# A twelve-stage transformer kernel: TensorE's products that nobody reads are taken out of four stage tails

## The chip, the core and the metric

The kernel is written for one core of a Trainium2 chip. The core has a matrix engine (TensorE; PE in the profile, its weight loads PEld), a vector engine (VectorE; DVE), an engine for functions of single elements (ScalarE; ACT), a general engine (GpSimd; POOL) and one that issues transfers (SyncE; SP). Each works through its own list of instructions, and they wait for each other by semaphores. TensorE writes its results to eight banks of PSUM. Its clock has two levels, 1.2 and 2.4 GHz; the profile calls them 0.5 and 1.0 of the granted clock. The metric is the time of one execution on the device in microseconds (us).

## What is computed

Four layers stand one after the other. Each is a half feed-forward step, an attention, and the same feed-forward step once more, always on a layer-normed x of 2048 tokens (4 batches of 512) by 128 columns:

```python
x = x + 0.5 * ffn(layernorm(x))
x = x + attn(layernorm(x))
x = x + 0.5 * ffn(layernorm(x))
```

Layer 0 has three linear maps with a tanh and a gated linear attention. Layer 1 has a mixture of eight experts, of which each token takes the best one, and an attention of 16 heads. Layer 2 has a mixture of eight experts with the best two per token, and a differential attention (two softmaxes, one subtracted from the other with a weight, then a norm per head and an output projection). Layer 3 has a mixture of eight small gated experts with the best two, and a second kind of differential attention. In every mixture the router's scores are a product of the layer-normed x with a 128 x 8 matrix.

## The kernel before

The program is twelve stages in a row: `ffn0`, `gla`, `ffn0`, `moe(1)`, `attention1`, `moe(1)`, `moe(2)`, `diff_attention(2)`, `moe(2)`, `ffn3`, `diff_attention(3)`, `ffn3`. Each stage is one block: every engine has its list for it, written out by hand, and the next block begins for all engines when all are at the end of this one. x stays on the chip (`X`, 16 tiles of 128 tokens; 4 tiles are a batch).

A mixture `moe` routes on VectorE, stores the layer-normed rows, gathers them by expert with indirect transfers, runs two matrix products per tile, scatters the results to memory (`y`) and, at its end, reads them back batch by batch (`N`, and `m_YB` for the second expert) and adds them into X on VectorE (L1519, L1521, L1525). A differential attention works through head groups (scores, exp, values); at its end VectorE normalizes the output of the last batch, TensorE projects it with `WO` (L2176, `project_out`), and VectorE adds it to X (L2448, L2452).

When the stage that follows is a mixture (`self.routes`), the tail of a stage also computes that mixture's router scores on TensorE, in `score_ahead`: for each batch it waits for X (`fresh`), transposes its four tiles (L355), ScalarE copies them out of PSUM (L368, `nT`), and four products with the router's matrix follow (L345), those of a batch behind the transposes of the next. All operands are float32; the profile records such a product as two instructions. This holds for two mixture tails (the second `moe(1)` and the second `moe(2)`) and for both differential attentions.

These four tails are called A (704 to 724 us of the profiled span, the second `moe(1)`), B (1260 to 1272, the first differential attention), C (1410 to 1434, the second `moe(2)`) and D (1722 to 1738, the second differential attention). In them TensorE also has products whose results are read by nobody. They multiply constants, in bf16, 128x128 by 128x512, into a PSUM bank that is not in use. The mixture has its own small function for it with `OHS` as the moving operand (L1237), the attentions use the method of the class (L333):

```python
def unread(self, pe, bank, n):
    for _ in range(n):
        pe.matmul(self.banks[bank].rearrange("p (m t) -> p m t", t=P), self.UPTOB[:],
                  self.identb[:].unsqueeze(1).broadcast_to([P, 4, P]), start=True, stop=True)
```

They stand between TensorE's waits: in a mixture 12, 10 and 6 of them around the waits for the scatters and for the first batch that is read back; in the first differential attention 4, 6, 3 and 5 around three waits for VectorE's normalization (`post`); in the second 3 ahead of the last batch's projection and 6 behind it.

Of the kernel before, what the change touches and what calls it, by code (L numbers as in the profile page):

```python
# [126 lines left out]
class Kernel:  # L127
# [890 lines left out]
    def moe(self, kind, half):  # L1018
# [107 lines left out]
        with nc.Block() as block:  # L1126
# [60 lines left out]
            def _(pe):  # L1187
# [47 lines left out]
                def unread(bank, n):  # L1235
                    for _ in range(n):
                        pe.matmul(banks[bank], self.identb[:], OHS[:, 0:4, :].rearrange("p m t -> p (m t)"),  # L1237
                                  start=True, stop=True)
# [40 lines left out]
                    if one and r in (2, 4, 6, 8):  # L1279
                        bias((2, 4, 6, 8).index(r))  # L1280
                if self.routes:
                    unread(3, 12)
                    for i in range(OUT_FLIGHT):
                        pe.wait_ge(scattered[i].sem, scattered[i].at(16 * len(range(i, T, OUT_FLIGHT))))
                    unread(3, 10)
                    pe.wait_ge(back[0].sem, back[0].at(16 * K))
                    unread(3, 6)
                self.score_ahead(pe, fresh)

            @block.scalar  # L1290
# [550 lines left out]
    def diff_attention(self, kind):  # L1841
# [177 lines left out]
        with nc.Block() as block:  # L2019
# [44 lines left out]
            def _(pe):  # L2064
# [90 lines left out]
                def turn_rows(b):  # L2155
                    if b == 0:
                        pe.wait_ge(S["reduced"].sem, S["reduced"].at(PK * items))
                    pe.wait_ge(S["post"].sem, S["post"].at(6 * b + 4))
                    out = banks[b if b + 1 < B else 4]
                    for j in range(TB):  # L2160
                        last = pe.transpose(out[:, j * P:(j + 1) * P], ON[:, b * TB + j, :], self.ident[:])
                    last.then_inc(turned.sem, 1)

                def project_out(b):
                    if kind == 2:
                        if b == 0:
                            pe.wait_ge(S["reduced"].sem, S["reduced"].at(PK * items))
                        pe.wait_ge(ready.sem, ready.at(b + 1))
                    else:
                        if b == 0:  # L2170
                            pe.wait_ge(S["weighed"].sem, S["weighed"].at(1))
                        pe.wait_ge(copied.sem, copied.at(b + 1))
                    if b + 1 == B:
                        pe.wait_ge(fresh.sem, fresh.at(1))
                    for j in range(TB):
                        last = pe.matmul(OUT[b][:, j * P:(j + 1) * P], ONT[:, b * L + j * P:b * L + (j + 1) * P],  # L2176
                                         WO[:], start=True, stop=True)
                    last.then_inc(proj.sem, 1)
# [54 lines left out]
                if kind == 3:  # L2233
                    pe.wait_ge(fresh.sem, fresh.at(B - 1))
                    self.score_ahead(pe, fresh, range(B - 1))
                    turn_rows(B - 1)
                    self.unread(pe, 5, 3)
                    project_out(B - 1)
                    self.unread(pe, 5, 6)
                    self.score_ahead(pe, fresh, range(B - 1, B))  # L2240
                else:
                    self.unread(pe, 4, 4)
                    pe.wait_ge(S["post"].sem, S["post"].at(6 * B - 3))
                    self.unread(pe, 4, 6)
                    pe.wait_ge(S["post"].sem, S["post"].at(6 * B - 1))
                    self.unread(pe, 4, 3)
                    pe.wait_ge(S["post"].sem, S["post"].at(6 * B))
                    self.unread(pe, 4, 5)
                    self.score_ahead(pe, fresh, range(1))
                    project_out(B - 1)  # L2250
                    self.score_ahead(pe, fresh, range(1, B))
# [806 lines left out]
```

## Time and profile before

| what | us |
|---|---|
| three timed runs | 1802.89, 1796.3, 1796.78 |
| their median | 1796.78 |
| the profiled execution | 1804.26 |
| span of that execution, first to last instruction | 1802.4 |
| TensorE busy in the span | 1488.7 (83%) |
| VectorE busy | 1071.7 (59%) |
| ScalarE busy | 1014.0 (56%) |

The profile is of one execution. Busy shares are averages over twelve stages with different limits; TensorE's mean granted clock over the span is 0.894.

### The profile page before, as it was taken

To read this page: it belongs to the slowest core of one execution; us is meant where nothing else is said; L and a number is where in the kernel's file an instruction comes from. 1 tells how busy PE (TensorE), PEld (TensorE's weight loads), DVE (VectorE), ACT (ScalarE), POOL (GpSimd) and SP (SyncE) were. 2 spreads that over 40 slices of the span, in tenths; PEclk is the share of its full clock that TensorE was granted. 3 is DMA by queue.
4 is the path that set the end of the run, shared out by engine and by line. 5 is a ranking of instruction groups with operands and counts; after the bars stand their busy time and mean duration, and the time that the engine had idled before them with its cause. 6 is when DMAs were issued, how large, how long until landed. Compare 5 with 4: busy or idle time off the path is not lost. (4 is left out here: it accounts for less than half of the span.)

```text
span 1802.4 us, 28355 instructions
## 1 busy us (share of the span) xinstructions
PE 1488.7 (83%) x8915; PEld 798.6 (44%) x8973; DVE 1071.7 (59%) x2685; ACT 1014.0 (56%) x2329; POOL 341.0 (19%) x474
## 2 busy tenths in 40 slices
PE   4796667999999869388399999998578896999889
PEld 4355563555555558378222222222367543222245
DVE  6577442333333444511689999995711466999656
ACT  3455454444544445344359898987344343888833
POOL 1231330000000033435122202010335200122100
PEclk8797687999999979599669999999689897999979
DMA  2003114130200133301412122102101303333000
GB/s 78 6 1 129 40 58 128 27 71 1 71 1 0 30 91 95 99 26 36 116 44 68 36 48 64 39 1 94 42 27 41 102 6 90 82 83 83 1 1 24
DMA packets 75068, 93.67 MB, mean 52 GB/s; under 512 B 11200, under 2 KB 61504, under 8 KB 74544
## 3 DMA queue, kind: packets, MB, share of 16 engines
q1 hardware_dynamic: 66832, 76.81, 15.1%
q0 software_dynamic: 6144, 12.60, 2.4%
q10 hardware_dynamic: 1952, 2.49, 0.6%
q8 instruction: 76, 1.25, 0.3%
q14 instruction: 64, 0.52, 0.1%
HBM read 57.16 MB, written 34.70 MB: 51 GB/s over the span
## 5 line engine op out<-in xcount | busy, mean ns | idle before, releaser
L2381 DVE TENSOR_REDUCE MAXI<-psum 128x1 f32<-128x512 f32 x768 | 473.1, 683 | 37.2 <-PE psum L2102 33.1
L2270 ACT ACTIVATE BIG<-psum 128x512 f32<-128x512 f32 x768 | 410.9, 608 | 62.1 <-PE psum L2123 55.6
L2102 PE MATMUL psum<-KM,QS 64*128 64x512 bf16 x768 | 255.7, 403 | 41.2 <-DVE MAXI L2381 25.2
L2867 ACT ACTIVATE BIG<-psum 128x512 f32<-128x512 f32 x256 | 149.1, 598 | 171.3 <-PE psum L2797 171.3
L2805 PE MATMUL psum<-BIG,N 128*128 128x512 f32 x512 | 238.1, 608 | 0.0
L2123 PE MATMUL psum<-QM,KM 64*128 64x512 bf16 x768 | 234.2, 387 | 2.2 <-DVE REST L2371 1.9
L2133 PE MATMUL psum<-BIG,VST 128*32 128x512 f32 x1536 | 205.3, 607 | 4.9 <-ACT OT L2284 4.2
L1487 DVE SCALAR_TENSOR_TENSOR m_Y<-psum,m_MASK,m_Y 128x128 f32 x124 | 43.5, 351 | 198.8 <-PE psum L1222 115.8
L2102 PEld LDWEIGHTS psum<-KM,QS 64*128 64x128 bf16 x768 | 56.9, 94 | 223.5 <-DVE MAXI L2381 194.9
L2920 DVE COPY OT<-psum 128x512 f32<-128x512 f32 x64 | 44.3, 692 | 186.6 <-PE psum L2805 186.6
L1222 PE MATMUL psum<-BIG,m_H 128*128 x992 | 140.3, 288 | 11.5 <-ACT m_H L1327 11.1
L2805 PEld LDWEIGHTS psum<-BIG,N 128*128 128x128 f32 x512 | 93.0, 191 | 119.4 <-issue 119.0
L1222 PEld LDWEIGHTS psum<-BIG,m_H 128*128 128x128 f32 x992 | 128.4, 202 | 13.9 <-issue 13.4
L1170 POOL DMA_INDIRECT y<-m_Y,m_ROWS x96 | 93.7, 976 | 165.1 <-DVE m_Y L1487 155.6
L1327 ACT ACTIVATE m_H<-psum 128x512 f32<-128x512 f32 x78 | 46.3, 594 | 126.6 <-PE psum L1205 78.2
L1162 POOL DMA_INDIRECT m_XG<-rows,m_ROWS x96 | 93.2, 971 | 80.9 <-DVE m_ROWS L1415 52.9
L1205 PE MATMUL psum<-m_XR,m_W 128*128 x624 | 99.3, 307 | 6.0 <-issue 4.2
L1308 ACT ACTIVATE m_W<-BIG 128x512 f32 x124 | 78.6, 634 | 42.7 <-DVE m_PLACE L1429 38.9
L2123 PEld LDWEIGHTS psum<-QM,KM 64*128 64x128 bf16 x768 | 57.0, 93 | 96.3 <-ACT BIG L2270 83.0
L2545 POOL CAST NM<-MAXI 128x16 bf16<-128x16 f32 x48 | 12.2, 254 | 431.2 <-DVE MAXI L2381 431.2
L1205 PEld LDWEIGHTS psum<-m_XR,m_W 128*128 128x128 f32 x624 | 86.3, 213 | 14.7 <-issue 11.8
L2816 PEld LDWEIGHTS psum<-WL,OT 128*128 128x128 f32 x512 | 67.2, 191 | 30.2 <-issue 30.1
(350 smaller groups left out, 2173.5 us busy)
## 6 DMA issues: line engine op xcount, KB each, us to landing
BIG<-in_w_dram SPq DMA_DIRECT2D x24, 512.0 KB
parts<-PART SPq DMA_DIRECT2D x24, 384.0 KB, 2.6
parts<-PART SPq DMA_DIRECT2D x24, 256.0 KB, 2.4
rows<-N SPq DMA_DIRECT2D x16, 256.0 KB, 2.7
N<-y SPq DMA_DIRECT2D x16, 256.0 KB, 4.3
QS<-parts SPq DMA_DIRECT2D x32, 128.0 KB, 3.9
QS<-parts SPq DMA_DIRECT2D x14, 256.0 KB, 5.9
parts<-PART SPq DMA_DIRECT2D x24, 128.0 KB, 2.0
```

What stands on the lines that cost most here:

```text
L1162: pool.indirect_dma_start(XG[:, r % AHEAD, :], None, rows_dram, bass.IndirectOffsetOnAxis(ap=ROWS[:, 0, r:r + 1].bitcast(U32), axis=0)).th ...
L1170: pool.indirect_dma_start(y_dram, bass.IndirectOffsetOnAxis(ap=ROWS[:, 1, r:r + 1].bitcast(U32), axis=0), Y[:, r, :], None).then_inc(scatt ...
L1205: last = pe.matmul(up_banks[r % len(up_banks)][:, it * P:(it + 1) * P], W[:, r % DEEP, it * P:(it + 1) * P], x, start=True, stop=True)
L1222: last = pe.matmul(down_at(r), H[:, r % HS, it * P:(it + 1) * P], DOWN[:, bass.ds(e, 1), it * P:(it + 1) * P].rearrange("p e n -> p (e n)" ...
L1308: act.activation(W[:, r % DEEP, :], UP[:, bass.ds(e, 1), :].rearrange("p e n -> p (e n)"), ACT.Copy).then_inc(S["copied"].sem, 1)
L2102: last = pe.matmul(peaks_at(PK * n + i)[:, k, :], QS[r, buf, g, qt * P:(qt + 1) * P], KM[r, buf, g, m, :], start=True, stop=True)
L2123: pe.matmul(bank_of(("score", n, i)), KM[r, buf, g, m, kt * P:(kt + 1) * P], QM[r, n % 2, MAPS[at] // slots, :], start=True, stop=True).th ...
L2133: last = pe.matmul(banks[4][32 * j:32 * j + 32, :], VST[:, n % 2, c, j // 2, :], EX[:, n % 2, c, j, :], start=c == 0 and n % GROUP == 0, s ...
L2270: act.activation(EX[:, n % 2, kt, MAPS[j], :], bank_of(("score", n, i)), ACT.Exp, scale=SM_SCALE).then_inc(S["exp"].sem, 1)
L2381: dve.tensor_reduce(MAXI[:, n % 2, qt, columns], peaks_at(PK * n + i), AX, ALU.max, negate=True).then_inc(S["reduced"].sem, 1)
L2805: last = pe.matmul(banks[4 + j], N[:, n // per_b * TB + kt, :], EX[:, n % 2, kt, j, :], start=kt == 0, stop=kt == TB - 1)
L2867: act.activation(EX[:, n % 2, kt, j, :], bank_of(("score", n, i)), ACT.Exp, scale=SM_SCALE, accum_out=SUMS[:, n % 2, j, kt:kt + 1]).then_i ...
```

## The change

All calls of both `unread` functions are removed; the waits around them stay, and so does the order of everything else. No engine but TensorE has any other instruction than before.

```diff
--- before.py
+++ after.py
@@ -1279,12 +1279,9 @@
                     if one and r in (2, 4, 6, 8):
                         bias((2, 4, 6, 8).index(r))
                 if self.routes:
-                    unread(3, 12)
                     for i in range(OUT_FLIGHT):
                         pe.wait_ge(scattered[i].sem, scattered[i].at(16 * len(range(i, T, OUT_FLIGHT))))
-                    unread(3, 10)
                     pe.wait_ge(back[0].sem, back[0].at(16 * K))
-                    unread(3, 6)
                 self.score_ahead(pe, fresh)
 
             @block.scalar
@@ -2234,18 +2231,12 @@
                     pe.wait_ge(fresh.sem, fresh.at(B - 1))
                     self.score_ahead(pe, fresh, range(B - 1))
                     turn_rows(B - 1)
-                    self.unread(pe, 5, 3)
                     project_out(B - 1)
-                    self.unread(pe, 5, 6)
                     self.score_ahead(pe, fresh, range(B - 1, B))
                 else:
-                    self.unread(pe, 4, 4)
                     pe.wait_ge(S["post"].sem, S["post"].at(6 * B - 3))
-                    self.unread(pe, 4, 6)
                     pe.wait_ge(S["post"].sem, S["post"].at(6 * B - 1))
-                    self.unread(pe, 4, 3)
                     pe.wait_ge(S["post"].sem, S["post"].at(6 * B))
-                    self.unread(pe, 4, 5)
                     self.score_ahead(pe, fresh, range(1))
                     project_out(B - 1)
                     self.score_ahead(pe, fresh, range(1, B))
```

In all 83 products go: 28 in each of the two mixture tails, 18 in the tail of the first differential attention, 9 in that of the second. The functions themselves remain in the file and are not called.

## Rows read from the trace of the kernel before

**Rows 1.** The page: its span, and TensorE's granted clock in 40 slices, in tenths.
```profile
span 1802.4 us, 28355 instructions
...
PEclk8797687999999979599669999999689897999979
```

**Rows 2.** Groups by line: line engine op names shapes xcount | busy us, mean ns | idle.
```profile
L1237 PE MATMUL psum<-m_OHS,identb 128*128 128x512 bf16 x54 | 12.7, 380 | 5.6 <-DMA y<-m_Y,m_ROWS 2.2 <-DMA N<-y 2.0 <-DMA m_YB<-y 1.3
...
L333 PE MATMUL psum<-identb,UPTOB 128*128 128x512 bf16 x27 | 7.5, 413 | 0.3 <-DVE TMP L2400 0.3
```

**Rows 3.** Windows: stretch length, busy (x) of PE PEld DVE ACT POOL, PEclk, DMA, GB/s.
```profile
703.90:712.09 8.19, 4.96 (x22) 1.93 (x22) 0.35 (x1) 0.00 (x0) 1.94 (x2) 1.00 0.46 137
713.36:723.66 10.30, 10.30 (x49) 9.90 (x47) 5.74 (x36) 2.39 (x4) 0.00 (x0) 0.50 0.00 1
715.17:723.66 8.49, 8.49 (x41) 8.39 (x40) 3.93 (x29) 1.79 (x3) 0.00 (x0) 0.50 0.00 0
1260.62:1265.50 4.88, 4.29 (x18) 1.32 (x16) 4.71 (x8) 0.26 (x1) 1.71 (x1) 1.00 0.14 53
1265.50:1272.40 6.90, 6.58 (x56) 6.25 (x56) 6.87 (x40) 2.39 (x4) 0.00 (x0) 1.00 0.00 0
1723.87:1730.00 6.13, 6.13 (x29) 5.90 (x30) 5.77 (x17) 1.19 (x2) 0.00 (x0) 0.50 0.00 0
1735.22:1737.62 2.40, 2.40 (x21) 2.31 (x20) 2.37 (x21) 0.60 (x1) 0.00 (x0) 1.00 0.00 0
```

**Rows 4.** Timeline of tail A: start us, us, engine line op [idle before <-releaser].
```profile
704.06 2.54 PE L1237 MATMUL psum<-m_OHS,identb 128*128 128x512 bf16 x11
...
712.09 1.54 PE L1237 MATMUL psum<-m_OHS,identb 128*128 128x512 bf16 x6 [2.01 <-DMA N<-y]
712.14 1.42 DVE L1521 TENSOR_TENSOR X<-N,X 128x512 f32<-128x512 f32 x2 [7.51 <-DMA N<-y]
...
713.42 1.92 PE L355 MATMUL psum<-ident,X 128*128 128x128 f32 x8
...
723.96 0.22 ACT L417 ACTIVATE rs<-rs 128x16 f32<-128x16 f32 x1 [2.88 <-PEq L1126]
```

**Rows 5.** Timeline of tail B, the same columns.
```profile
1257.70 2.92 PE L2176 MATMUL psum<-WO,V 128*128 128x128 f32 x24
...
1264.83 0.63 DVE L2452 TENSOR_TENSOR X<-psum,X 128x512 f32<-128x512 f32 x1
...
1265.51 0.66 PE L355 MATMUL psum<-ident,X 128*128 128x128 f32 x4 [0.33 <-DVE X L2452]
...
1272.79 0.22 ACT L417 ACTIVATE rs<-rs 128x16 f32<-128x16 f32 x1 [1.50 <-PEq L2019]
```

**Rows 6.** Timeline of TensorE at the start of tail D's first transposes.
```profile
1723.87 1.54 PE L355 MATMUL psum<-ident,X 128*128 128x128 f32 x6 [2.29 <-DVE X L2448]
```

**Rows 7.** Timeline of tail C, the same columns.
```profile
1420.36 0.66 PE L355 MATMUL psum<-ident,X 128*128 128x128 f32 x4 [0.71 <-DVE X L1525]
...
1422.48 0.57 ACT L368 ACTIVATE nT<-psum 128x512 f32<-128x512 f32 x1
...
1430.33 3.42 PE L345 MATMUL psum<-centred,nT 128*128 128x8 f32 x16
```

**Rows 8.** Timeline of tail D and the start of the last stage.
```profile
1730.73 1.49 PE L333 MATMUL psum<-identb,UPTOB 128*128 128x512 bf16 x3
1730.98 0.60 ACT L2289 ACTIVATE V<-psum 128x512 f32<-128x512 f32 x1 [4.51 <-PE psum L2161]
...
1734.04 1.13 DVE L2448 SCALAR_TENSOR_TENSOR X<-psum,RM,X 128x128 f32<-128x128 f32 x4 [2.10 <-PE psum L2176]
...
1738.03 3.67 PE L1634 MATMUL psum<-nT,f3w 128*128 128x512 f32 x8 [0.41 <-PEq L2019]
...
1746.06 1.88 PE L1640 MATMUL psum<-identb,f3parts 128*24 128x128 bf16 x16 [4.36 <-DVE f3parts L1776]
```

**Rows 9.** Timeline of the earlier ffn3 stage, the same operation as the last row.
```profile
1442.28 1.06 PE L1640 MATMUL psum<-identb,f3parts 128*24 128x128 bf16 x16
```

## The prediction

> **What bounds the kernel now.** The kernel is twelve stages one after the other, and the edits sit in the last 10 to 20 us of four of them. So the page comes first, to see whether one engine bounds the whole. TensorE's clock line has most slices near full speed, but the ones that hold or follow the four tails (slices 17, 29, 32 and 39 of 40) stand at 5, 6, 8 and 7 tenths [rows 1]: there the clock moves. The chain of waits on the page reaches back only into the last stage and says nothing of the tails. For them I read the groups by line (how many of these products there are), then the windows (which clock was granted where), then the timeline of each tail (what each instruction waits for).
>
> The groups show 81 records for the 83 products that the program issues (56 of L1237, 27 of L333; two records are missing): 12.7 and 7.5 us of TensorE [rows 2]. These 20 us are no estimate of a gain, as the products stand where TensorE waits for others. What matters is, for each tail, whether TensorE's own work sets the end of the stage, whether one of these products stood in front of real work, and which clock the real work got before and gets after. The tails are taken in order of time, A to D.
>
> **The price of the clock.** The real work of a tail is score_ahead: for each of four batches, four transposes and four router products in float32, the latter recorded as two instructions each, every one with its own weight load. At the low level (0.50, so 1.2 GHz) 40 loads take 8.49 us in A, 0.212 us apiece; at the full level (1.00, 2.4 GHz) 20 take 2.40 us in D, 0.120 us apiece [rows 3]. Each such instruction costs 0.092 us more at the low level, wherever TensorE is what the others wait for.
>
> **Tail A (704 to 724 us).** Twenty-eight products go. TensorE sets the end: its last product ends at 723.66, and ScalarE's first instruction of the next stage, L417 at 723.96, waits for TensorE's sequencer at the end of the block [rows 3, 4]. The clock was low from 713.36 to that end although the products were there [rows 3]. Without them TensorE is idle from about 704 until X arrives, so it is low here after as well, and the clock costs nothing. But the last six products start at 712.09 and run 1.54 us, while batch 0 of X is ready half way through DVE's pair that begins at 712.14 and takes 1.42, that is at 712.85; the first transpose comes at 713.42 [rows 4]. Without the six it can start at about 712.9. From 715.17 on TensorE has no gap, so a chain that starts 0.5 us earlier ends 0.5 us earlier: **-0.5 us**. Bounds: 0, if batch 1 holds the chain at 715.17, and -0.6, if the start follows X at once.
>
> **Tail B (1260 to 1272 us).** Eighteen products go, and here they held the clock: they fill 4.29 of the 4.88 us between the projection, which ends at 1260.62, and batch 0 of X, at 1.00 throughout [rows 3, 5]. No real work was behind them: the first transpose, at 1265.50, waits for DVE's X, which ends at 1265.46 [rows 5]. Without them TensorE stands idle for 4.9 us. One place of the trace answers to this: in D TensorE had nothing to do for 2.29 us before 1723.87, and from there on it worked at 0.50 through 6.13 us of just such transposes and scores [rows 3, 6]. So I take the clock as low when X arrives, and low to the end. Between 1265.50 and 1272.40 lie 56 loads (16 of transposes, 8 of the projection L2176, 32 of scores): 56 x 0.212 = 11.9 us, which ends at 1277.4 in place of 1272.4. **+5.0 us**, and all of it shows, since L417 comes 0.39 us after TensorE's end here too [rows 5]. Bounds: 0, if the clock holds; +5.2 (56 x 0.092), if the short gaps of the stretch stay too.
>
> A rule of the Trainium skill speaks against the change here: the page "TensorE: Matmul & The Clock Gate", section "Why this matters for your kernels", advises against leaving TensorE idle between bursts of products in mid-kernel, since its clock then falls to the lower level. The trace agrees in D (2.29 us idle, then 0.50). By that rule alone every filled gap was worth a full clock, and the sum would be that of the second rival below; by the rows, A had lost the clock with its products in place.
>
> **Tail C (1410 to 1434 us).** Twenty-eight products go. The first four transposes go from 0.66 us to 0.85 (four at 0.212), but they start at 1420.36 and ScalarE, which scales rows until then, takes them only at 1422.48: 1.3 us of cover [rows 7]. With that cover gone it would cost 0.2. The last sixteen score instructions take 3.42 us, the low level already, before the change [rows 7]. **0**, bounds 0 and +0.2.
>
> **Tail D (1722 to 1738 us).** Nine products go. The first three stood in the way: ScalarE has copied the rows at 1731.58 (1730.98 and 0.60), while the three run from 1730.73 for 1.49 us, to 1732.22. The projection behind them can now start at 1731.65 and, at 0.212 each, its eight instructions end at 1733.35. DVE then adds, 1.13 us from 1734.04 before; now X is ready at about 1734.65 and not 1735.17: 0.55 us earlier [rows 8]. The other six, with the projection, brought the clock back: it was 0.50 until 1730 and 1.00 in the last 2.40 us [rows 3]. Without them these last 20 instructions cost 20 x 0.212 = 4.24 us, 1.84 more. **+1.3 us** together. Bounds: -0.5 (the clock comes back with the projection alone) and +1.9 (no earlier start). The next stage's first eight instructions, at 1738.03 for 3.67 us, then start at the low level; but L1640, which TensorE does next, comes at 1746.06, when DVE has done its routing [rows 8], and moves along with the stage. That covers them even at twice their time; without the cover they would cost up to 3.7. If their later run keeps the clock up until the sixteen L1640, these take 1.06 us as in the stage of that kind before, and not 1.88 [rows 8, 9]: a gain of 0.8 that I leave out of the sum and keep for the range.
>
> **Sum.** -0.5 + 5.0 + 0 + 1.3 = **+5.8 us**. The profiled execution took 1804.26 us (span 1802.4), so it would take 1810.1. It lies 7.5 us above the median of the three timed runs, which differ by 6.6 us among themselves; I carry the difference over to that median: 1796.78 + 5.8 = 1802.6 us, or 0.32% more. About 0.5% (9.0 us) is what a measurement of this kernel can tell from no change, so the likeliest reading is no change, a little up.
>
> **Rivals.**
> *The clock comes back inside B.* The projection stands between the transposes there, and in D a projection, with the nine products around it, brought the clock back. If it returns after the first 16 instructions (3.4 us at 0.212, at 1268.9), the other 40 take 4.8 us and end at 1273.7, or some 1274.5 if it falls again at the end. B then costs about 2.1, the sum is +2.9 and the time 1799.7. Against it: 6.13 us of transposes and scores in D stayed at 0.50 [rows 3].
>
> *Slower by more than half a per cent: in the timed runs the products hold the clock in A.* The trace is one execution, and in it the clock fell at 713.36, just as the real work began [rows 3]. In one in which it falls only after the scores, the 48 instructions from 713.42 take 48 x 0.120 = 5.8 us and end near 719.2, 3.9 us before the 723.15 that they reach without the products. A is then +3.9 in place of -0.5, the sum +10.2 and the time 1807.0. It decides at one point: the clock at about 713 us before the change. For it: executions before differ by just such amounts, and until 712.09 the clock was 1.00 [rows 3]. Against it: the profile. The skill's rule, named above, leads here.
>
> *The change does not do what it says: the clock holds through B's gap without the products.* Then -0.5 + 0 + 0 + 1.3 = +0.8: 1797.6, or 1796.8 with the gain at L1640. For it: in A a gap of 2.01 us lay within a stretch at 1.00 [rows 3, 4]. Against it: the fall in D after 2.29 us [rows 6].
>
> **How the numbers follow.** The forecast 0.50; the clock back in B 0.21; A held 0.22; nothing 0.07. Each case also carries a spread: once a tail ends elsewhere, every later change of the clock can come a little earlier or later, and the times before already differ by 6.6 us. I allow 3 us for it at either end: 1799.7 down to 1796.7 and 1807.0 up to 1810. That is the range; it leaves out half of the last case and the outer part of the second rival, some 0.15 in all. Slower by over 0.5% (above 1805.8): two thirds of A held, and a fifth of the forecast, 0.25. Faster by over 0.5% (below 1787.8) is in none of the cases, only in their spread: 0.03. The rest, 0.72, is no change.
>
> **What would show it.** B decides: after the projection an idle stretch of some 4.9 us, then 0.50, and the last sixteen scores in 3.4 us rather than 1.9. In A the first transpose should follow X within 0.1 us. In C the last sixteen take 3.4 us as before. In D the projection follows ScalarE's copy at once, and the last 20 instructions take 4.2 us. The forecast is wrong if B shows 1.00 throughout, if the runs of before had the clock in A, or if shifts of the clock in the stages between outweigh 6 us.

## The result, and the profile after

| | before | after |
|---|---|---|
| median of 14 timed runs, us | 1798.12 | 1806.82 |
| lowest and highest, us | 1795.19, 1802.89 | 1801.68, 1813.18 |
| profiled execution, us (span) | 1804.26 (1802.4) | 1808.43 (1806.6) |

The ratio of after to before is 1.0051, with a 95% interval of [1.0037, 1.0066]: slower by 0.51%, 8.7 us by the medians. The forecast was 1802.6 us, +5.8. The measured time lies inside its range and at the edge of what the text counted as no change; the sum of the likeliest case is too small, and it is nearest to that of the second rival (+10.2 us, 1807.0). That the two times agree within 0.2 us is luck: the rival's was added to 1796.78, and the median before is now 1798.12; in the differences 1.5 us are left.

The page of the kernel after: the span, the busy time of the engines, and the granted clock in 40 slices.

```profile
span 1806.6 us, 28195 instructions
...
PE 1477.4 (82%) x8834; PEld 797.6 (44%) x8890; DVE 1071.6 (59%) x2685; ACT 1014.3 (56%) x2329; POOL 341.8 (19%) x474
...
PEclk7697787999999968599679999999688696999969
```

TensorE is busy 11.3 us less than before and the kernel is slower. The windows of the tails that answer to [rows 3] (stretch, length, busy time and count of PE, PEld, DVE, ACT and POOL, granted clock, DMA share, GB/s):

```profile
713.18:723.35 10.17, 10.17 (x48) 9.84 (x48) 6.34 (x36) 2.39 (x4) 0.00 (x0) 0.50 0.12 35
1258.56:1263.55 4.99, 0.01 (x1) 0.03 (x1) 4.82 (x9) 0.26 (x1) 1.70 (x1) 0.77 0.13 51
1263.55:1268.03 4.48, 4.48 (x21) 4.29 (x22) 4.48 (x21) 1.19 (x2) 0.00 (x0) 0.50 0.01 4
1263.55:1272.40 8.85, 8.85 (x56) 8.64 (x56) 6.87 (x40) 2.39 (x4) 0.00 (x0) 0.69 0.01 2
1736.73:1741.06 4.33, 4.33 (x20) 4.24 (x20) 2.48 (x21) 0.60 (x1) 0.00 (x0) 0.50 0.00 0
```

In A the 48 instructions run at 0.50 in 10.17 us. In B TensorE has nothing to do for the 4.99 us ahead of X; its clock falls in them (0.77 on average), the work starts at 0.50, and from 1268.03 on part of it runs at the full level again: 0.69 over 56 instructions that took 6.90 us at 1.00 [rows 3]. In D the last twenty take 4.33 us at 0.50 in place of 2.40. The same tails in the timelines (start, length, engine, line, operation, idle time before and what ended it; line numbers behind the edits are up to 9 lower here). A, to be read beside [rows 4]:

```profile
712.34 0.69 DVE L1518 TENSOR_TENSOR X<-N,X 128x512 f32<-128x512 f32 x1 [5.94 <-DMA N<-y]
...
713.18 1.94 PE L355 MATMUL psum<-ident,X 128*128 128x128 f32 x8 [7.41 <-DVE X L1518]
...
720.02 3.42 PE L345 MATMUL psum<-centred,nT 128*128 128x8 f32 x16
...
723.74 0.22 ACT L417 ACTIVATE rs<-rs 128x16 f32<-128x16 f32 x1 [2.88 <-PEq L1126]
```

X of batch 0 is done at 713.03 (712.34 and 0.69), the first transpose follows 0.15 us later and not 0.6, and the next stage's L417 comes 10.71 us after X; before it was 11.13 (712.83 to 723.96). B, beside [rows 5]:

```profile
1262.78 0.63 DVE L2443 TENSOR_TENSOR X<-psum,X 128x512 f32<-128x512 f32 x1
...
1263.55 1.08 PE L355 MATMUL psum<-ident,X 128*128 128x128 f32 x4 [4.99 <-DVE X L2443]
...
1270.14 2.34 PE L345 MATMUL psum<-centred,nT 128*128 128x8 f32 x16
...
1272.78 0.22 ACT L417 ACTIVATE rs<-rs 128x16 f32<-128x16 f32 x1 [1.84 <-PEq L2016]
```

From X (1263.41) to L417 it is 9.37 us, against 7.33 before: +2.0. D, beside [rows 8]:

```profile
1732.72 0.60 ACT L2280 ACTIVATE V<-psum 128x512 f32<-128x512 f32 x1 [4.21 <-PE psum L2158]
...
1733.37 2.07 PE L2173 MATMUL psum<-WO,V 128*128 128x128 f32 x8 [0.69 <-ACT V L2280]
...
1735.55 1.13 DVE L2439 SCALAR_TENSOR_TENSOR X<-psum,RM,X 128x128 f32<-128x128 f32 x4 [1.88 <-PE psum L2173]
...
1737.64 3.42 PE L345 MATMUL psum<-centred,nT 128*128 128x8 f32 x16
...
1741.36 0.22 ACT L417 ACTIVATE rs<-rs 128x16 f32<-128x16 f32 x1 [2.88 <-PEq L2016]
```

The projection starts 0.05 us behind ScalarE's copy, as forecast (0.43 before), but takes 2.07 us. From TensorE's transposes of the last rows on, the end of the stage comes after 9.77 us, against 8.16 before: +1.6.

By these two profiles alone the parts that the change touches come to -0.4 (A), +2.0 (B), -0.5 (C, from X to L417: 13.75 before, 13.24 after) and +1.6 (D): 2.7 us, where the spans differ by 4.2 and the medians by 8.7. The rest lies outside these parts, where the instructions are the same. The stretch from L417 behind C to X in D took 3.8 us more after than before (293.6 and 289.8), and over the thirteen profiles of this case it goes from 289.8 to 295.1. Each profile is one execution, and one pair of them can't account for the time. How the executions differ is what the experiments had to find.

### The profile page after: what moved, and what is told of

Its sections match the earlier page's. It is cut to its first block and busy times, and to the rows that moved or that the text cites. A ratio compares the mean times of both kernels' runs of the same rounds, so it can differ in the third digit from the quotient of the medians.

```text
span 1806.6 us, 28195 instructions
## 1 busy us (share of the span) xinstructions
PE 1477.4 (82%) x8834; PEld 797.6 (44%) x8890; DVE 1071.6 (59%) x2685; ACT 1014.3 (56%) x2329; POOL 341.8 (19%) x474
## 5 line engine op out<-in xcount | busy, mean ns | idle before, releaser
L1222 PE MATMUL psum<-BIG,m_H 128*128 x992 | 140.7, 289 | 11.3 <-ACT m_H L1324 9.7
L1322 ACT ACTIVATE m_H<-psum,m_B 128x128 f32<-128x128 f32 x184 | 52.6, 370 | 49.7 <-PE psum L1205 24.7
```

Source lines behind the costliest of these rows:

```text
L1222: last = pe.matmul(down_at(r), H[:, r % HS, it * P:(it + 1) * P], DOWN[:, bass.ds(e, 1), it * P:(it + 1) * P].rearrange("p e n -> p (e n)" ...
```

## The experiments

A number recurs below: from the end of DVE's X of batch 0 (in D of the third batch, for which TensorE waits there) to the start of L417 in the next stage, read from each kernel's own timeline, as above. It is called the length of a tail. A kernel that leaves a tail as it was gives one more profile of that tail.

**Each tail by itself: A.** Only the products of tail A go (`one` is true in the mixture of layer 1, so in A, and false in C).

```diff
-                    unread(3, 12)
+                    unread(3, 12 if not one else 0)
...
-                    unread(3, 10)
+                    unread(3, 10 if not one else 0)
...
-                    unread(3, 6)
+                    unread(3, 6 if not one else 0)
```

> Only tail A loses its 28 products; B, C and D keep theirs. The forecast (the clock is low in A either way, and the last six products are in the way) expects -0.5 us against the kernel before, a ratio near 0.9997, and in the trace the low clock from the first transpose on and 10.7 us from X (batch 0) to the next stage. The rival (in most executions the products hold the clock in A) expects about +3.9 us, 1.002, with the same trace here, since without the products both have the low clock; it is the time, and the tail A of the kernels that keep it, that tell.

Measured: 1.0015 [1.0003, 1.0027], 1802.08 us against 1799.21. Slower, by 2.7 us; the forecast's -0.5 is outside the interval. Tail A is 10.71 long, at the low level:

```profile
714.37:724.54 10.17, 10.17 (x48) 9.80 (x48) 6.23 (x36) 2.39 (x4) 0.00 (x0) 0.50 0.11 31
```

**Only B.**

```diff
-                    self.unread(pe, 4, 4)
...
-                    self.unread(pe, 4, 6)
...
-                    self.unread(pe, 4, 3)
...
-                    self.unread(pe, 4, 5)
```

> Only tail B loses its 18 products. The forecast expects +5.0 us (1.0028), and 11.9 us for the 56 instructions behind X at 0.50 throughout. The rival (the clock comes back after the projection, as in the one profile of the changed kernel) expects about +2.1 us (1.0012) and 9.3 us from X to the next stage with a change from 0.50 to 1.00 in between. If it is now one and now the other, the mean lies between, 1.0012 to 1.0028. Tail A keeps its products: the forecast expects 11.1 us from X to the next stage there, the rival on A some 7 us.

Measured: 1.0007 [0.9991, 1.0023], 1799.69 against 1799.21. The time does not separate the theories. Its windows do more. The first is tail A, with all of its products in place, and the second is tail B without:

```profile
713.32:719.10 5.78, 5.53 (x49) 5.28 (x47) 5.71 (x36) 2.28 (x4) 0.00 (x0) 1.00 0.01 2
1258.32:1270.10 11.78, 11.78 (x56) 11.59 (x56) 6.87 (x40) 2.39 (x4) 0.00 (x0) 0.50 0.01 1
```

B is low throughout and 12.37 long, 5.0 more than before: the forecast's case, which the profile of the changed kernel had not shown. And A is at 1.00 here, which is called held below: the transposes and scores take 5.78 us, and the tail is 6.73 long, not 11.13. What the profile of before showed of A is not what this execution did with the same instructions.

**Only C.**

```diff
-                    unread(3, 12)
+                    unread(3, 12 if one else 0)
```

and the same for the 10 and the 6.

> Only tail C loses its 28 products. The forecast expects 0 (0.9995 to 1.0005): ScalarE takes the first transposes late anyway, and the last sixteen router instructions run at the low level with and without them. A rival theory that the products of C still help the stage behind it (ffn3, whose first products ran partly at the low level in both profiles) expects +1 to +2.5 us (1.0006 to 1.0014). Tails A and B keep their products and give one more look at each.

Measured: 0.9998 [0.9984, 1.0012], 1798.17 against 1799.21. No difference seen, as forecast, within some 2.5 us. Tail A, again with its products, and tail C without:

```profile
712.58:718.40 5.82, 5.57 (x49) 5.28 (x47) 5.72 (x36) 2.28 (x4) 0.00 (x0) 1.00 0.01 3
1411.40:1424.30 12.90, 10.51 (x48) 9.92 (x48) 10.39 (x42) 5.99 (x16) 0.00 (x0) 0.50 0.25 67
```

A is held a second time (6.74), and C is 13.50 long, between the lengths with products in the other traces (12.65 to 13.75).

**Only D.**

```diff
-                    self.unread(pe, 5, 3)
...
-                    self.unread(pe, 5, 6)
```

> Only tail D loses its 9 products. The forecast, corrected by the changed kernel's profile, expects +1.6 us (1.0009): the last twenty instructions at 0.50 in 4.3 us in place of 2.40, and a projection that starts 0.4 us earlier behind ScalarE's copy. The rival (the clock returns with the projection alone) expects -0.5 us. Tails A, B and C keep theirs: the time from X to the next stage in A is about 11.1 us if the clock falls there before X as in the first profile, about 7 if the products held it.

Measured: 1.0012 [0.9996, 1.0027], 1800.92 against 1799.21: unclear, on the side of the forecast. The windows of D (without) and A (with):

```profile
1719.12:1728.90 9.78, 7.48 (x60) 6.72 (x60) 9.44 (x43) 2.97 (x6) 0.00 (x0) 1.00 0.00 0
714.80:720.50 5.70, 5.45 (x49) 5.21 (x47) 5.66 (x36) 2.28 (x4) 0.00 (x0) 1.00 0.00 1
```

And TensorE's timeline at the start of D, to be read beside [rows 6]:

```profile
1719.12 1.09 PE L355 MATMUL psum<-ident,X 128*128 128x128 f32 x8 [2.29 <-DVE X L2446]
```

In this execution D kept the full clock without any product (10.21 long), and A with its products a third time (6.73). D's clock changes from execution to execution by itself: with its products D was 14.19, 14.19, 10.22, 12.85, 14.20 and 10.22 long in six traces. The idle stretch of 2.29 us ahead of its first transposes, which no removed product fills, stands in eleven of the thirteen traces of this case; behind it these transposes ran at 0.50 in six of them (1723.87 in [rows 6] is one) and at 1.00 in five, as here. Compared at the same course of the clock, D is 10.21 without its products and 10.22 with them where the clock is full throughout, and 15.81 without (two later traces) and 14.19 or 14.20 with where it is low at the first transposes: nothing in the one course, +1.6 us in the other.

**Is it the clock, or the presence of the products?** All 83 stay in the list, with 8 columns in place of 512.

```diff
-            pe.matmul(self.banks[bank].rearrange("p (m t) -> p m t", t=P), self.UPTOB[:],
-                      self.identb[:].unsqueeze(1).broadcast_to([P, 4, P]), start=True, stop=True)
+            pe.matmul(self.banks[bank][:, 0:E], self.UPTOB[:], self.identb[:, 0:E], start=True, stop=True)
...
-                        pe.matmul(banks[bank], self.identb[:], OHS[:, 0:4, :].rearrange("p m t -> p (m t)"),
-                                  start=True, stop=True)
+                        pe.matmul(banks[bank][:, 0:E], self.identb[:], OHS[:, 0, 0:E], start=True, stop=True)
```

> All 83 products stay, in the same places of TensorE's list, but each has 8 columns in place of 512, so they keep TensorE busy for hardly any time. If the clock is what the products gave, this kernel behaves like the changed one: a ratio of 1.003 to 1.006 against the kernel before, the low clock in A (10.7 us from X to the next stage) and B at 9.4 to 12.4 us. If it is their mere presence (their place in the list, the fetching of code, the spacing of the waits), it behaves like the kernel before: 0.9985 to 1.0015, A mostly at 6.7 and B at 7.3.

Measured: 1.0043 [1.0022, 1.0064], 1808.96 against 1799.33. It behaves like the changed kernel, though every instruction is there. Tails A and B:

```profile
715.14:725.34 10.20, 10.20 (x48) 9.94 (x48) 6.22 (x36) 2.39 (x4) 0.00 (x0) 0.50 0.01 2
1266.48:1277.70 11.22, 10.91 (x56) 10.62 (x56) 6.96 (x40) 2.39 (x4) 0.00 (x0) 0.58 0.00 0
```

A is low (10.65 long; 48 instructions in 10.20 us are 0.212 apiece, the price of the low level), B mostly low (11.61). So it is TensorE's work in the products, and with it the clock, and neither their place in the list of instructions nor the waits.

**Without the gap in A.** The second batch of A's products grows from 10 to 19, and the last six go.

```diff
-                    unread(3, 10)
+                    unread(3, 19 if one else 10)
...
-                    unread(3, 6)
+                    unread(3, 0 if one else 6)
```

> Only tail A changes: the second batch of products grows from 10 to 19, so that it reaches almost to X, and the last six go. The theory of the clock (A held in most executions, lost in some because of the 2 us gap ahead of the last six) expects the full clock in A in every execution and no product in the way: about 6.2 us from X to the next stage in place of 6.7 (held) or 11.1 (lost), 1 to 2 us less than before on average, a ratio of 0.9989 to 0.9995. The forecast's step on A (the clock is low there whatever the products do) expects the last sixteen at 3.4 us and a gain of 0.5 us at most.

Measured: 1.0004 [0.9988, 1.0019], 1800.47 against 1799.33: no gain seen. TensorE's timeline, and two windows:

```profile
708.48 4.26 PE L1237 MATMUL psum<-m_OHS,identb 128*128 128x512 bf16 x19 [1.17 <-DMA y<-m_Y,m_ROWS]
713.05 1.25 PE L355 MATMUL psum<-ident,X 128*128 128x128 f32 x8 [0.31 <-DVE X L1521]
...
717.14 3.18 PE L345 MATMUL psum<-centred,nT 128*128 128x8 f32 x16
```

```profile
707.00:713.00 6.00, 4.57 (x21) 1.77 (x19) 0.79 (x2) 0.00 (x0) 0.07 (x1) 1.00 0.52 154
...
717.00:718.00 1.00, 1.00 (x9) 1.00 (x8) 1.00 (x9) 0.60 (x1) 0.00 (x0) 0.71 0.00 0
```

The clock is full until X and over the transposes, which start 0.15 us behind it, as wanted. But it falls within the last sixteen scores (0.71 in that microsecond; 3.18 us in place of 1.91), and the tail is 7.72 long, 1.0 more than the 6.73 of a tail with the six. A second profile with the same A, that of the kernel under "Products where the clock falls, first try", has it 7.84 long. The six that stand in the way also keep the clock up over the work behind them.

**Only the last six of A.**

```diff
-                    unread(3, 6)
+                    unread(3, 0 if one else 6)
```

> Only the last six products of A go; the 12 and the 10 stay. The forecast's step expects the first transpose 0.5 us earlier behind X and -0.5 us in all. The theory that these six hold the clock over the transposes expects that it falls before or at the first transposes here, A at 10.7 us like the kernel without any, and +2 to +3 us on average (1.001 to 1.002). If the first 22 alone hold it as well, A is at about 6.2 and the ratio 0.9995.

Measured: 1.0017 [1.0002, 1.0031], 1802.3 against 1799.33. As much as without all 28. Two microseconds of its tail A:

```profile
714.00:715.00 1.00, 0.98 (x7) 0.74 (x7) 1.00 (x5) 0.91 (x2) 0.00 (x0) 1.00 0.36 102
715.00:716.00 1.00, 1.00 (x7) 1.00 (x7) 1.00 (x5) 0.29 (x1) 0.00 (x0) 0.50 0.00 0
```

The first transposes are full, the rest is low; the tail is 9.98 long. So A needs these six; whether they would hold the clock without the other 22 was not tried.

**The complement: A put back into the changed kernel.** The edit of the first experiment, the other way round, on the kernel after.

```diff
+                    unread(3, 12 if one else 0)
...
+                    unread(3, 10 if one else 0)
...
+                    unread(3, 6 if one else 0)
```

> The changed kernel with the products of A put back; B, C and D stay without. If A is worth 2.7 us, as its removal alone measured, this kernel lies 2.7 us below the changed one: a ratio against the kernel before of 1.003 to 1.004, with A mostly at 6.7 us and B at 9.4 to 12.4. The forecast's step on A expects 0.5 us above the changed kernel, 1.0054.

Measured: 1.0036 [1.0023, 1.0049], 1804.61 against 1798.64. From 1.0051 that is 0.0015 less, the same 2.7 us as by A's removal alone, though this difference is uncertain by about 0.002. Tails A (with) and B (without):

```profile
715.33:721.11 5.78, 5.53 (x49) 5.28 (x47) 5.73 (x36) 2.28 (x4) 0.00 (x0) 1.00 0.01 2
1260.62:1272.46 11.84, 11.84 (x56) 11.64 (x56) 6.88 (x40) 2.39 (x4) 0.00 (x0) 0.50 0.00 1
```

A is held a fourth time (6.73); B is low a second time, with 11.84 us for the 56 instructions, and 12.38 long.

**B put back into the changed kernel.** The four lines of the second experiment return to the kernel after.

```diff
+                    self.unread(pe, 4, 4)
...
+                    self.unread(pe, 4, 6)
...
+                    self.unread(pe, 4, 3)
...
+                    self.unread(pe, 4, 5)
```

> The changed kernel with the products of B put back; A, C and D stay without. If B costs 5.0 us, as forecast, the ratio against the kernel before is about 1.0023 (8.7 less 5.0, that is 3.7 us); if it costs 2 us (the clock comes back), 1.0037; if only 1.3 us, as its removal alone measured, 1.0041. B at 7.3 us and A at 10.7 from X to the next stage.

Measured: 1.0016 [1.0003, 1.003], 1802.97 against 1798.64. From 1.0051 that is 0.0035 less, or 6.3 us for B this way and 1.3 the other. Each of the two is uncertain by about 0.0015 to 0.002; their middle is 3.8 us. B is 7.33 long, and A without products low once more:

```profile
711.04:721.20 10.16, 10.16 (x48) 9.80 (x48) 6.24 (x36) 2.39 (x4) 0.00 (x0) 0.50 0.12 34
```

**Products where the clock falls, first try.** A as in the kernel with 19; in C five behind each batch's scores; in D ten ahead of the first transposes and six ahead of the last rows', none between these and the projection (the six behind it stay).

```diff
+            if between and b + 1 < B:
+                between()
...
+                self.score_ahead(pe, fresh, between=None if one else lambda: unread(3, 5))
...
+                    self.unread(pe, 4, 10)
                     pe.wait_ge(fresh.sem, fresh.at(B - 1))
                     self.score_ahead(pe, fresh, range(B - 1))
+                    self.unread(pe, 4, 6)
                     turn_rows(B - 1)
-                    self.unread(pe, 5, 3)
```

> Products are put where the earlier traces show that the clock falls ahead of real work: A as in the kernel with the longer second batch; in C five behind the scores of each batch but the last; in D ten ahead of the first transposes, six behind the third batch's scores, and none between the copy and the projection. The theory of the clock expects A at 6.2 us, C 1.9 us shorter from its last batch on (the last sixteen at 1.9 us) and the first products of ffn3 at the full level (another 1 to 2 us), D at 10.2 us in every execution: together -4 to -8 us, a ratio of 0.9955 to 0.998, faster than both kernels. If the products delay the real work instead, 1.000 or more.

Measured: 0.9994 [0.9978, 1.001], 1797.59 against 1799.33: no gain seen. Two windows, of C and of the stage behind it, and D's timeline:

```profile
1414.60:1425.40 10.80, 9.16 (x62) 6.58 (x63) 10.27 (x42) 5.88 (x16) 0.00 (x0) 1.00 0.27 68
...
1438.00:1439.00 1.00, 1.00 (x2) 0.46 (x2) 1.00 (x3) 0.00 (x0) 0.00 (x0) 0.50 0.00 0
```

```profile
1721.58 0.69 DVE L2410 TENSOR_TENSOR TMP<-N 128x512 f32<-128x512 f32 x1
...
1721.94 1.46 PE L333 MATMUL psum<-identb,UPTOB 128*128 128x512 bf16 x6
...
1723.23 0.60 PE L2163 MATMUL psum<-ident,N 128*128 128x128 f32 x4
...
1723.87 0.60 ACT L2292 ACTIVATE V<-psum 128x512 f32<-128x512 f32 x1 [3.69 <-PE psum L2163]
```

C runs at 1.00 and is 11.25 long, some 1.4 to 2.5 us shorter than any C before. Part of it may go back: in the next stage TensorE is through early, waits, and loses the clock at 1438 (0.50); how much that costs was not measured. In D the six products hold up the transposes of the last rows: DVE's rows they need are ready by 1721.54, as its next operation starts at 1721.58, and the transposes start only at 1723.23, behind the six. D is 11.41 long at the full clock, where 10.2 is possible.

**Second try, which beats both kernels.** A with 12, 19 and 6; C as in the first try; in D the ten, and then the three and the six as before.

```diff
-                    unread(3, 10)
+                    unread(3, 19 if one else 10)
...
-                self.score_ahead(pe, fresh)
+                self.score_ahead(pe, fresh, between=None if one else lambda: unread(3, 5))
...
+                    self.unread(pe, 4, 10)
                     pe.wait_ge(fresh.sem, fresh.at(B - 1))
```

> A version that is to beat both kernels. A: 12, 19 and 6 products, so that no gap is left and the last six still stand over the transposes; C: five behind each batch's scores but the last, as before; D: ten ahead of the first transposes, then the three and the six of the kernel before. The theory of the clock expects A at 6.7 us from X to the next stage in every execution, C at 11.2 (12.6 to 13.8 without), D at 10.2 (10.2 to 14.2 without): about -1 in A, -2 in C, -2 in D on average, a ratio of 0.996 to 0.998. A rival: what C wins is given back in the stage behind it, whose TensorE then waits with nothing to do and loses the clock there, as one trace showed; then 0.998 to 0.9995.

Measured: 0.9971 [0.996, 0.9982], 1792.29 against 1798.64: 5.2 us faster than before by the ratio, and 0.8% ahead of the changed kernel. A, C and D:

```profile
714.47:720.20 5.73, 5.48 (x49) 5.24 (x47) 5.67 (x36) 2.28 (x4) 0.00 (x0) 1.00 0.01 3
1412.89:1424.00 11.11, 9.21 (x63) 6.58 (x63) 10.26 (x42) 5.88 (x16) 0.00 (x0) 1.00 0.27 68
1715.62:1725.40 9.78, 9.43 (x69) 7.50 (x69) 9.44 (x43) 2.97 (x6) 0.00 (x0) 1.00 0.01 2
```

All three run at 1.00, and are 6.79, 11.57 and 10.21 long. Which of the three parts gives how much of the 5.2 us was not tried.

## Why the prediction was right or wrong

**The price of the clock: right.** 0.212 us apiece was forecast for the low level; 48 instructions took 10.17 us after (0.212), 56 took 11.78 and 11.84 in B (0.210 and 0.211). At the full level 0.120 was forecast; A held, 48 in 5.78 with short gaps.

**A: wrong, and the largest miss.** The forecast was -0.5; A's removal costs 2.7 us (1.0015 [1.0003, 1.0027]), and putting A back into the changed kernel gives the same, with a wider uncertainty. The step that failed is "so it is low here after as well, and the clock costs nothing": it took the clock of one profile for that of the kernel, and that the runs of before might have the clock in A is what the prediction itself named as a sign of being wrong. With the products as before, A was 11.13 long in the profile of before and 6.73 to 6.74 in four others; without them 10.71 in all three. So the change gave -0.4 in the execution that was read and +4.0 in the four others; together they make +3.1. The second rival had this, with its point of decision (the clock at 713 us) and its price (+3.9); it was given 0.22. The part of the step on the six that stand in the way held (transposes 0.15 us behind X), but the same six carry the clock past X, which the forecast did not see.

**B: the mechanism right, the size not always.** The idle stretch is there (4.99 us), the clock falls in it, and the tail grew from 7.33 to 12.37 and 12.38 in two of three profiles, the forecast +5.0. In the third it grew to 9.37, because the clock came back, which is the first rival at its price of 2.1. B kept was 7.33 or 7.34 long in all nine traces that kept it, so here the variation came with the change. The mean of the three is +4.0; the two measurements of time, 1.3 and 6.3 us, have it between them. The row that the prediction took the fall from was a weak reason: it rested on the 2.29 us of idle time in D behind which the clock was low [rows 6], and behind the same 2.29 us it was full in five of eleven profiles. That B's longer gap lost it in all three was not in that row.

**C: right, as far as it was measured.** 0 was forecast, 0.9998 [0.9984, 1.0012] measured. The last sixteen took 3.42 us as before, and the first transposes (1.09 us, 0.85 was counted) were done ahead of ScalarE's copy.

**D: right in one course of the clock, and there 0.3 too small.** The mis-sized term is the projection: 8 x 0.212 = 1.70 us was counted, and it took 2.07, as the end of the last product was left out. The start behind ScalarE's copy (0.05 us) and the last twenty (4.33 us against 4.24) came as forecast. From X on, D grew by only 0.5 in these two profiles (14.19 to 14.69), because the clock fell later in it after. The prediction took the low clock at D's start for given; the change does not touch it, and where it is full the nine products are worth nothing (10.21 and 10.22). In time D alone is 1.0012 with an interval that reaches below 1.

**The sum.** The tails' means by the traces are +3.1 (A), +4.0 (B), +0.5 (C, inside its own scatter) and between 0 and +1.6 (D, by the course of its clock): 7.6 to 9.2 us, against the measured 8.7. This is an estimate from three to six profiles of each kind; the stages between the tails, which vary by several us, are not in it. The forecast's 5.8 lacks 3.6 in A and has 1.0 too much in B. The direction held, and so did the range, but its upper end came from the second rival: the forecast's own 1802.6 with its 3 us of spread ends at 1805.6, below the measured time. The expectation of no change, a little up, rested on A.

The rule of the Trainium skill that was weighed (the page "TensorE: Matmul & The Clock Gate", "Why this matters for your kernels", on idle gaps between bursts) came nearer to A than the single profile did: by the rule the filled gaps were worth a full clock, and four of five profiles of A agree (in the first of them 5.78 us at 1.00).

**What stays open.** How often A is lost with its products and how often B recovers without is known from five and three profiles only, and what decides between the courses of the clock with the same instructions is not shown. The time of B by itself is not measured better than 1 to 6 us.

## What to carry to other kernels

Products that nobody reads can be worth more than they cost where TensorE waits ahead of work that sets the end of a stage; ask of each group which clock the work behind it gets, not how long the group takes. One profile shows one course of the clock: where a step rests on the moment at which the clock fell, take several profiles of the same kernel before pricing it. Products that stand in front of real work may still pay, if they carry the clock over it.

## What the runs showed of the hardware

The same instructions ran at either level in different executions of kernels that are the same up to their end: the 48 of tail A in 10.2 us (713.42 to 723.66, [rows 3, 4]) or in 5.78. Over the timed runs of one kernel the time goes by and large with the mean granted clock: the kernel after took 1801.68 us in a run at 0.889 and 1813.18 in one at 0.881. And a stretch in which TensorE is busy with transposes and scores throughout can lose the clock all the same: in the kernel with 19 products in A it fell from 1.00 within a microsecond that was busy from end to end. The same idle stretch of 2.29 us in D was followed by 0.50 in six profiles and by 1.00 in five.
